# Decoder block on eight cores: batch 0's tokens loaded first, a shorter logistic series, the norm's ratio on VectorE, and new orders of work

**Profile.** One profiled execution on the slowest core, in us unless ns is written; L12 is line 12 of the kernel. 1 busy time (PEld: TensorE's weight loads), 2 busy tenths in 40 slices (PEclk: granted clock), 3 DMA queues, 4 the chain that ended last, 5 costly groups with the idle time before them and its releaser, 6 DMA issues.

```text
span 296.5 us, 5457 instructions; the slowest of 8 cores (292.5 to 296.5 us)
## 1 busy us (share of the span) xinstructions
PE 257.3 (87%) x1924; PEld 195.7 (66%) x1924; DVE 225.1 (76%) x615; ACT 197.6 (67%) x312; POOL 81.3 (27%) x232
## 2 busy tenths in 40 slices
PE   3853985196899999999989988999999999999994
PEld 2431741174546689866657865678888777888883
DVE  1498986896998999979779989989986861384333
ACT  3136696866985799667987758588996389417530
POOL 4200587301564126131512161251101005110000
PEclk9979597579999999999999999999999999999999
DMA  5999964000001100000030010000000100001001
GB/s 149 307 314 334 311 99 63 0 0 1 2 2 17 19 2 1 2 0 1 2 32 7 1 38 0 2 2 0 1 2 0 38 1 2 2 0 39 0 0 35
DMA packets 22476, 13.56 MB, mean 46 GB/s; under 512 B 17777, under 2 KB 21297, under 8 KB 21938
## 3 DMA queue, kind: packets, MB, share of 16 engines
q1 hardware_dynamic: 22450, 13.23, 16.7%
HBM read 12.18 MB, written 1.05 MB: 45 GB/s over the span
## 4 chain that ended last, share of the span: by engine, by line
PE 66%; DVE 16%; ACT 9%; issue 4%; DMA 3%; POOL 1%; SPq 0%; DVEq 0%; POOLq 0%; ACTq 0%
PE ps L1214 20%; PE ps L1205 11%; PE ps L1194 5%; PE ps L1029 4%; PE ps L997 3%; DVE q_pad L1877 3%; PE ps L979 3%; DMA x_all<-in_x 3%; PE ps L1064 2%; PE ps L1020 2%; PE ps L1085 2%; DVE prod_sb L812 2%; PE ps L1133 2%; PE ps L1124 2%; PE ps L1054 2%
## 5 line engine op out<-in xcount | busy, mean ns | idle before, releaser
L1214 PE MATMUL ps<-moe_sb,relu_sb 128*128 128x256 f32 x288 | 66.7, 381 | 1.2 <-ACT relu_sb L1412 0.9
L1214 PEld LDWEIGHTS ps<-moe_sb,relu_sb 128*128 128x128 f32 x288 | 53.2, 190 | 9.4 <-ACT relu_sb L1412 1.3
L1984 DVE SCALAR_TENSOR_TENSOR x_all<-ps,gate,x_all 128x256 f32<-128x256 f32 x64 | 27.9, 477 | 17.3 <-PE ps L1214 17.1
L1542 POOL TENSOR_SCALAR_AFFINE_SELECT probs<-probs 128x256 f32<-128x256 f32 (+1 forms) x48 | 25.3, 538 | 48.5 <-ACT probs L1267 46.8
L1877 DVE TENSOR_REDUCE q_pad<-ps 128x2 f16<-128x512 f32 (+1 forms) x48 | 29.4, 687 | 3.0 <-PE ps L979 2.8
L1205 PE MATMUL ps<-y_hi,moe_sb 128*128 128x256 f16 x192 | 28.9, 273 | 0.0
L1409 ACT ACTIVATE relu_sb<-ps,moe_back 128x512 f32<-128x512 f32 x27 | 18.5, 685 | 14.1 <-PE ps L1205 10.8
L1267 ACT ACTIVATE probs<-ps 128x512 f32<-128x512 f32 x48 | 24.8, 601 | 3.0 <-PE ps L979 3.0
L1412 ACT ACTIVATE relu_sb<-relu_sb 128x512 f32<-128x512 f32 x36 | 22.7, 630 | 1.1
L1267 ACT ACTIVATE q_t<-ps 128x1024 f16<-128x1024 f16 x16 | 16.1, 1029 | 9.7 <-PE ps L1020 9.7
L1205 PEld LDWEIGHTS ps<-y_hi,moe_sb 128*128 128x128 f16 x192 | 18.2, 98 | 3.1 <-issue 0.6
(11 more groups left out here) (219 smaller groups left out, 555.6 us busy)
## 6 DMA issues: line engine op xcount, KB each, us to landing
moe_sb<-in_moe_t SPq DMA_DIRECT2D x2, 2304.0 KB, 18.8
probs<-in_w_t SPq DMA_DIRECT2D x2, 1024.0 KB, 10.6
ctx_all<-in_ctx_in SPq DMA_DIRECT2D x4, 256.0 KB, 7.0
x_all<-in_x SPq DMA_DIRECT2D x4, 256.0 KB, 13.2
v_all<-in_ctx_in SPq DMA_DIRECT2D x8, 128.0 KB, 4.8
out_x<-x_all SPq DMA_DIRECT2D x4, 256.0 KB, 2.2
wkv_sb<-in_wkv_t SPq DMA_DIRECT2D x1, 512.0 KB, 8.3
b_sb<-in_b SPq DMA_DIRECT2D x1, 512.0 KB, 6.8
```

Source lines behind the costliest of these rows:

```text
L1214: last = mm(down_ps[:, t * 256:(t + 1) * 256], relu_sb[:, g % HIDDEN_BUFFERS, m, t * 128:(t + 1) * 128], moe2_sb[:, m, at:at + 256], start ...
L1542: g.affine_select(out=diagonal, in_=diagonal, compare_op=ALU.is_ge, fill=0.0, base=0, pattern=[[0, len(heads)], [1, 128]], channel_multipl ...
L1984: last = v.scalar_tensor_tensor(sums, down_ps[:, n * 256:(n + 1) * 256], w, sums, ALU.mult, ALU.add)
```

**Starting point.**

| what | value |
|---|---|
| time, median of 3 runs | 297.75 us (297.67 to 297.97) |
| the profiled execution's own time | 298.44 us |
| its span, slowest core (all: 292.5 to 296.5) | 296.5 us |
| TensorE busy | 257.3 us, 87% |
| VectorE busy | 225.1 us, 76% |
| ScalarE busy | 197.6 us, 67% |
| GpSimd busy | 81.3 us, 27% |
| chain that ended last | PE 66%, DVE 16%, ACT 9%, issue 4%, DMA 3%, POOL 1% |
| moved by DMA | 13.56 MB |

**Task.**

```python
x = x + tanh(g_xattn[0]) * L0_xattn(layernorm(x), ctx)   # spectral attention, below
x = x + tanh(g_ffn[0])   * L0_ffn(layernorm(x))          # 256 -> 1024 -> 256, activations to 8 bits, weights to -1, 0, 1
x = x + tanh(g_xattn[1]) * L1_xattn(layernorm(x), ctx, ctx)  # causal softmax attention, 16 heads
x = x + tanh(g_ffn[1])   * L1_ffn(layernorm(x))          # 8 experts (top 2 weigh) and a shared one

def L0_xattn(query, memory):
    s = sigmoid(norm(query, axis=-1))
    for _ in range(10):
        s = 3.9 * s * (1.0 - s)                          # the logistic series
    q = query * (1.0 + 0.1 * (s[..., None] - 0.5))
    q = q * (1.0 + 0.1 * wave[None, :, None])            # wave: constants, one for each token
    Q, K, V = q @ Wq.T + bq, mem @ Wk.T + bk, mem @ Wv.T + bv   # mem = memory * constant
    # fft over the tokens, two quaternion products, inverse fft, real part
    return ifft(hamilton(hamilton(fft(Q) * filt, fft(K) * filt), fft(V) * filt)).real
```

**Modification.** Batch 0's tokens are loaded ahead of its context and the DFT matrix. The series is carried as u = -3.9 s, for which a step is u (u + 3.9), one operation on VectorE and two on GpSimd, where it took two and three. The product of wave and 1/sqrt(var + eps) is taken apart from the series. VectorE forms var / (var + eps) with a reciprocal, and GpSimd takes its square root first and 1/sqrt(var + eps) second, with one semaphore for each. All four lists are reordered; of three of them the parts up to batch 0's softmax attention are shown. Spin1, a pair of matmuls that nothing reads, goes.

```diff
 ORDER_PE = """
 a0 ctx
 w1 spin0
-a0 proj_kv keys dft proj_q
+a0 proj_kv keys dft
+p0 ident
+a0 proj_q nyquist
 p0 wsum
-a0 nyquist
 a1 ctx
 h0 inverse
-a1 proj_kv keys
+a1 proj_kv
 f0 int1_T ffn1_0 ffn1_1 int2_T ffn2
-a1 dft
-w1 spin1
-a1 proj_q
-p0 ident
-b0 mask0 query_T0 query_T1 mask1 mask2 max0 max1 max2
+a1 keys dft proj_q
+b0 query_T0 mask0 mask1
 a1 nyquist
-b0 mask3
+b0 query_T1 max0 max1 mask2 max2
...
 ORDER_ACT = """
-a0 split ctx sig proj_kv keys
-p0 small
-a0 dft proj_q
-p0 sums
+a0 sig split ctx proj_kv keys dft proj_q
+p0 small sums
 a0 nyquist
-p0 round0 round1 round2
 a1 split
-p0 round3
+p0 round0
 a1 ctx
-p0 ternary0 ternary1 ternary2
+p0 round1 round2 round3 ternary0 ternary1
+f0 centre int1
 a1 sig
-f0 centre
+f0 int1_T gelu0
 a1 proj_kv
-f0 int1 int1_T gelu0 gelu1
-a1 keys
-p0 ternary3
-f0 int2 int2_T
-p0 ssq0
-a1 query dft
+f0 gelu1 int2
+p0 ternary2 ternary3
+f0 int2_T
+a1 query keys dft
+a2 split
 b0 qpad
...
 ORDER_DVE = """
 p0 warm
-a0 split stats
+a0 stats split sig
 p0 bias ident
-a0 sig logistic0 logistic1 logistic2 query proj_kv
-k0 kv_mat
-p0 small
-k0 kv_re
+a0 logistic0 logistic1 logistic2 query proj_kv
+k0 kv_mat kv_re
 a0 proj_q
 k0 kv_im
-h0 q_mat ham0 ham1 ham2
+h0 q_mat ham0 ham1
+p0 small
+h0 ham2 ham3
 p0 wsum
-h0 ham3 spectrum
-a1 stats split
-p0 clip0 clip1 clip2
+h0 spectrum
+a1 stats
+p0 clip0 clip1
 h0 x1
-f0 centre
-a1 sig
-f0 int1
+f0 centre int1
+p0 clip2
+a1 split sig
+f0 ffn1_0
+a1 proj_kv
+f0 amax0 ffn1_1
+k1 kv_mat
 p0 clip3
-a1 proj_kv
-f0 ffn1_0 amax0 ffn1_1
-k1 kv_mat
 f0 amax1 int2
...
-        VE_A, RSTD_A, SD, NRM, EXPN, ONE_E, SIG, OMS, RS, MOD, ROWS, SHIFT = (st_a[:, n] for n in range(12))
+        VE_A, RSTD_A, RATIO, NRM, EXPN, ONE_E, SIG, OMS, WAVED, MOD, ROWS, SHIFT = (st_a[:, n] for n in range(12))
...
-                eng.tensor_scalar(OMS[:, n], SIG[:, n], -1.0, 1.0, ALU.mult, ALU.add)
-                link(eng.tensor_scalar(RS[:, n], SIG[:, n], LOGISTIC_R, None, ALU.mult))
-                link.mark(eng.tensor_tensor(SIG[:, n], RS[:, n], OMS[:, n], ALU.mult))
+                if series == 0:
+                    eng.tensor_tensor(WAVED[:, n], RSTD_A[:, n], per_batch(wave_sb[:, :], g), ALU.mult)
+                    eng.tensor_scalar(OMS[:, n], SIG[:, n], -1.0, 1.0, ALU.mult, ALU.add)
+                    link(eng.tensor_scalar(SIG[:, n], SIG[:, n], -LOGISTIC_R * LOGISTIC_R, None, ALU.mult))
+                else:
+                    link(eng.tensor_scalar(OMS[:, n], SIG[:, n], LOGISTIC_R, None, ALU.add))
+                link.mark(eng.tensor_tensor(SIG[:, n], SIG[:, n], OMS[:, n], ALU.mult))
             if r == 2:
                 link.settle()
-                link(eng.tensor_scalar(MOD[:, n], SIG[:, n], 0.1, 1.0 - 0.05, ALU.mult, ALU.add))
-                eng.wait_ge(s_wave_in, 16)
-                link(eng.tensor_tensor(MOD[:, n], MOD[:, n], per_batch(wave_sb[:, :], g), ALU.mult))
-                last = eng.tensor_tensor(ROWS[:, n], MOD[:, n], RSTD_A[:, n], ALU.mult)
+                link(eng.tensor_scalar(MOD[:, n], SIG[:, n], -0.1 / LOGISTIC_R, 1.0 - 0.05, ALU.mult, ALU.add))
+                last = eng.tensor_tensor(ROWS[:, n], MOD[:, n], WAVED[:, n], ALU.mult)
...
+            load_tokens(0)
             load_context(0)
             load(dft_sb[:], dft, s_dft_in)
-            load_tokens(0)
             load(wkv_sb[:], wkv_t, s_wkv_in)
...
                 if name == "stats":
                     n = STAT_GROUPS[it]
-                    link_s.start(it)
                     pool.wait_ge(s_stats_a, it + 1)
-                    link_s(g.tensor_scalar(VE_A[:, n], mv_a[:, n, :, 1], EPS, None, ALU.add))
-                    g.tensor_tensor(RSTD_A[:, n], VE_A[:, n], per_batch(powers[:, 0, :], it), ALU.pow)
-                    link_s(g.tensor_tensor(SD[:, n], mv_a[:, n, :, 1], per_batch(powers[:, 1, :], it), ALU.pow))
-                    g.tensor_tensor(NRM[:, n], SD[:, n], RSTD_A[:, n], ALU.mult).then_inc(s_cols_a, 1)
+                    g.tensor_tensor(NRM[:, n], RATIO[:, n], per_batch(powers[:, 1, :], it), ALU.pow).then_inc(s_cols_a, 1)
+                    g.tensor_tensor(RSTD_A[:, n], VE_A[:, n], per_batch(powers[:, 0, :], it), ALU.pow).then_inc(s_rstd, 1)
                 elif name.startswith("logistic"):
                     r = int(name[8:])
                     if first(it):
                         return
                     if r == 0:
                         pool.wait_ge(s_sig, it + 1)
+                        pool.wait_ge(s_rstd, it + 1)
+                        pool.wait_ge(s_wave_in, 16)
...
 
                 n = STAT_GROUPS[0]
                 if r == 0:
+                    dve.wait_ge(s_rstd, 1)
+                    dve.wait_ge(s_wave_in, 16)
+                    v.tensor_tensor(WAVED[:, n], RSTD_A[:, n], per_batch(wave_sb[:, :], 0), ALU.mult)
                     dve.wait_ge(s_sig, 1)
                 for series in range(4 * r, min(4 * r + 4, LOGISTIC_STEPS)):
                     if series:
                         link_l.settle()
-                    link_l(v.tensor_scalar(OMS[:, n], SIG[:, n], -1.0, 1.0, ALU.mult, ALU.add))
-                    link_l.mark(v.scalar_tensor_tensor(SIG[:, n], SIG[:, n], LOGISTIC_R, OMS[:, n], ALU.mult, ALU.mult))
+                    if series:
+                        link_l.mark(v.scalar_tensor_tensor(SIG[:, n], SIG[:, n], LOGISTIC_R, SIG[:, n], ALU.add, ALU.mult))
+                    else:
+                        link_l(v.tensor_scalar(OMS[:, n], SIG[:, n], -1.0, 1.0, ALU.mult, ALU.add))
+                        link_l.mark(v.scalar_tensor_tensor(SIG[:, n], SIG[:, n], -LOGISTIC_R * LOGISTIC_R, OMS[:, n],
+                                                           ALU.mult, ALU.mult))
                 if r == 2:
                     link_l.settle()
-                    link_l(v.tensor_scalar(MOD[:, n], SIG[:, n], 0.1, 1.0 - 0.05, ALU.mult, ALU.add))
-                    dve.wait_ge(s_wave_in, 16)
-                    link_l(v.tensor_tensor(MOD[:, n], MOD[:, n], per_batch(wave_sb[:, :], 0), ALU.mult))
-                    v.tensor_tensor(ROWS[:, n], MOD[:, n], RSTD_A[:, n], ALU.mult).then_inc(s_rows_first, 1)
+                    link_l(v.tensor_scalar(MOD[:, n], SIG[:, n], -0.1 / LOGISTIC_R, 1.0 - 0.05, ALU.mult, ALU.add))
+                    v.tensor_tensor(ROWS[:, n], MOD[:, n], WAVED[:, n], ALU.mult).then_inc(s_rows_first, 1)
 
             def stage_a(it, name):
                 if name.startswith("logistic"):
...
                     for b in range(n.start, n.stop):
                         for t in range(TILES):
                             last = v.bn_aggr(mv_a[:, b, t, :], bn_a[:, b, t, :])
-                    last.then_inc(s_stats_a, 1)
+                    link_a(last)
+                    link_a(v.tensor_scalar(VE_A[:, n], mv_a[:, n, :, 1], EPS, None, ALU.add))
+                    link_a(v.reciprocal(RATIO[:, n], VE_A[:, n]))
+                    v.tensor_tensor(RATIO[:, n], RATIO[:, n], mv_a[:, n, :, 1], ALU.mult).then_inc(s_stats_a, 1)
                 elif name == "sig":
                     dve.wait_ge(s_expn, it + 1)
                     n = STAT_GROUPS[it]
...
```

More of the change, by code:

```diff
@@ L86 @@
 w1 spin0
-a0 proj_kv keys dft proj_q
+a0 proj_kv keys dft
+p0 ident
+a0 proj_q nyquist
 p0 wsum
-a0 nyquist
 a1 ctx
 h0 inverse
-a1 proj_kv keys
+a1 proj_kv
 f0 int1_T ffn1_0 ffn1_1 int2_T ffn2
-a1 dft
-w1 spin1
-a1 proj_q
-p0 ident
-b0 mask0 query_T0 query_T1 mask1 mask2 max0 max1 max2
+a1 keys dft proj_q
+b0 query_T0 mask0 mask1
 a1 nyquist
-b0 mask3
+b0 query_T1 max0 max1 mask2 max2
 a2 ctx
-b0 max3 shift0 mask4 max4 mask5 exp0 max5 exp1 exp2 shift1
+b0 mask3 max3 shift0 mask4 max4 mask5 exp0 max5 exp1 exp2 shift1
 a2 proj_kv
@@ L111 @@
 a2 proj_q
-f1 ffn1_0
+f1 ffn1_0 ffn1_1
 a2 nyquist
+b0 moe
 a3 ctx
-b0 moe
-f1 ffn1_1
-e0 up0 up1
 b0 logits
-e0 up2 up3 up4 down0
+e0 up0 up1 up2 up3
 f1 int2_T
-e0 up5
+e0 up4
 f1 ffn2
-e0 down1 down2
-p0 norms
[L125 to L130, removed]
+e0 down0 down1 down2 up5 down3
+h2 inverse
+b1 query_T0 mask0 mask1 query_T1 mask2 max0 max1 max2
+e0 up6 up7
+b1 mask3 max3
+p0 norms
+b1 shift0 mask4 mask5 max4 exp0 max5 exp1
 e0 down4
@@ L135 @@
 b1 exp3 mix0 exp4 exp5
-f2 ffn1_0 ffn1_1
+f2 ffn1_0
 e0 down6
+f2 ffn1_1
 b1 mix1 heads
-a3 proj_kv keys
-e0 down7
-a3 dft
+a3 proj_kv keys dft
 f2 int2_T
@@ L146 @@
 a3 proj_q
-e0 up8
+e0 up8 down7 down8
+b2 query_T0 mask0 query_T1 mask1 max0 max1
 a3 nyquist
[L149 to L154, removed]
+e1 up0
+b2 mask2 max2 mask3 max3 mask4 mask5 shift0 max4
+e1 up1
+b2 exp0 max5
 e1 up2
+b2 exp1 exp2 shift1
+e1 down0 down1
 b2 exp3 mix0
-e1 down1
+e1 down2
 h3 inverse
 b2 exp4 exp5
-e1 up3 down2
+e1 up3 up4
 b2 mix1
-e1 up4
+e1 up5
 b2 heads
 f3 int1_T
[L165 to L169, removed]
+e1 up6
+f3 ffn1_0 ffn1_1
+e1 down3 down4 down5
 b2 moe
-e1 down6 down7
+e1 up7 down6 down7
 f3 int2_T
@@ L178 @@
 e2 down0
-b3 query_T0 query_T1 mask0 mask1 mask2 max0 max1 max2 mask3 max3
```

(197 more changed lines are left out.)

**After the run.** Run time went down by 1.2%.

The changed kernel took 295.2 us in the median of six executions (293.74 to 315.98), the kernel before 297.86 us; the ratio is 0.988 with a 95% interval of 0.9842 to 0.9918.

A forecast was written before the change was run, and what follows sets the result against it. The start was taken as bound by latency, the rest from about 74 us by TensorE. 3 us from batch 0's earlier arrival plus 1.2 us from ScalarE's orders, less 0.3 us in the body, gave 293.9 us, range 290.8 to 297.3.

The forecast's parts named there:

- what the start keeps: Start up to batch 0's attention: 3 us from loads and series plus 1.2 us from ScalarE's orders, 4.2 us in all.
- what the later lists do: New orders in the body, the full stretch: taken as neutral, with 0.3 us lost to them.
- The start is bound by latency and the rest by TensorE: Whole kernel: TensorE often idles before about 74 us, then is busy nine tenths or more of nearly every slice.
- Tokens near 5 us, DFT matrix near 7 us: Loads at the start: tokens land 4.3 us sooner than 9.26 us; DFT matrix, there at 5.01 us before, moves to third place.
- the context's arm: Start: context's transform (3.78 us), a copy, key and value projection (3.70 us) end last, near 15.5 us.
- The hamilton products 3 us earlier: VectorE at the start: raw keys and values taken up near 15.5 us, not 18.68 us; 3 us survive.
- hidden behind VectorE's products: Query's transform on TensorE at the start: any speedup is covered by the keys' and values' products.
- The faster rate: Query's transform, now directly behind the keys on TensorE, may not take 3.66 us; counted as hidden.
- That makes the query tokens ready some 6.5 us sooner: Query's arm at the start: 4.3 us from tokens, 1.8 us from nine operations fewer, about 0.6 us from ratio and product.
- The gain that survives is 3 us: Start: with the context's arm ending last, 3 us of the query's gain remain, 1 us at the pessimistic landing.
- ScalarE's reordering worth 1 to 1.5 us: ScalarE before batch 0's centring: one ternary cast and some clips go behind, context's split ahead of rounding; 1 to 1.5 us.

**Why the prediction was right, and where it was wrong.**

The forecast was 293.9 us, and the measured time is 294.55 us (295.2 us over all six executions). Main cause of the gain: batch 0 reaches its softmax attention 3.7 us earlier (68.25 us for 71.93 us in the median core of the traced executions), since the new load order, the new lists and the new series shorten the same latency-bound start. In the time neither lists nor series do it alone: with the old lists put back the kernel took 299.5 us, with the old series and norm put back 298.4 us, for 298.1 us before. The load order adds 1.8 us: with the old one put back the kernel took 296.4 us.

The nearness of the sum is in part luck. It took 4.2 us for the start and lost 0.3 us behind it, 3.9 us in all. Measured in the median core of the traced executions, the start won 4.4 us up to batch 0's centring, of which 3.7 us were left at its first maximum, and the stretch behind it won 1.1 us; of these 4.8 us some 3.6 us are seen in the time. Two terms were wrong, what the start keeps (0.5 us too much) and what the later lists do (1.4 us too little), and one was missing, what is lost on the way from the spans to the time (1.2 us); they nearly cancelled.

- The start is bound by latency and the rest by TensorE: right. From batch 0's first maximum to the end every traced core of the kernel before takes 223.0 to 223.2 us, whatever its start, and its span follows from when it gets there.
- Tokens near 5 us, DFT matrix near 7 us: they landed at 3.92 and 7.51 us in the slowest core. That the context's arm (its transform and the projection to keys and values) then ends last was right in six of eight cores, where VectorE waited up to 1.72 us for ScalarE's half of the keys and values. In the slowest core the arm ended later than the 15.5 us forecast, at 16.5 us: the matrix came 0.5 us later than estimated, and the projection took 4.40 us, not 3.70.
- The hamilton products 3 us earlier: 28.40 to 25.41 us in the compared cores. Right in size, but not by the context's arm alone. That arm gave 2.05 us. The other 0.94 us came nearly all from the query's transform and projection, which the forecast called hidden behind VectorE's products. In the kernel before they weren't: VectorE waited 0.85 us for them, with the transform at 3.66 us behind 3.69 us of idle time. Directly behind the keys it took 1.95 us, and the wait was gone. The faster rate was foreseen, its worth put at nothing.
- "That makes the query tokens ready some 6.5 us sooner" (its terms add up to 6.7): they came 3.7 us sooner (14.30 us for 18.03). VectorE's list has the addition on the bias ahead of the series, and it waited until 10.62 us for a load, with the series' start value ready at 8.8 us. In this core it cost nothing in the end, as TensorE took up the query only at 17.20 us, after the keys.
- "The gain that survives is 3 us": the step that failed is the one behind it, that the shorter series is hidden once the context's arm ends last. With the old series and norm put back the kernel took 3.8 us more, and 3.2 us of these are there in the cores that weren't at a low clock. VectorE's list is one queue, in which batch 0's keys and values stand behind the series (1.1 us at the hamilton products), and GpSimd runs a series too, for batches 1 to 3, with batch 0's scale of the second quantisation right behind it (3.0 us late in all). In the changed kernel that series ends at 50.7 us and the scale starts at 50.81; in the kernel before there were 1.5 us to spare, so the chain shown for it doesn't hint at GpSimd. The Trainium skill, "PSUM — Partial Sum Buffer", section "Engine vs sequencer instructions", calls the queues of ScalarE, VectorE and GpSimd strict FIFO; by that rule a term hidden behind one arm still delays all that stands behind it on its engine, and the traces agree.
- ScalarE's reordering worth 1 to 1.5 us: centring comes 4.2 us earlier for 3.0 us at the hamilton products, so 1.2 us. Right, and it is the lists': with the old ones put back 13.7 us lie between the two steps in the median core, and 12.5 us with the new ones. But 0.7 us of it are lost again behind the centring, as GpSimd has nothing to spare there: at the scale of the second quantisation 3.9 us are left in the median core, and 3.7 us at the first maximum.
- The later lists neutral, with 0.3 us lost: missed. The stretch from the first maximum to the end fell from 223.0 to 221.9 us, and with old later lists it was 223.4 to 223.9 us; in the time that comparison shows only 0.25 us (294.8 for 294.55 us), which its interval doesn't part from nothing.
- What the forecast had no term for is that the time is that of the slowest of eight cores, and that a core can lose 2 to 4 us to a low clock in the inverse and the next projection. With the old lists the median core was 0.85 us faster than before and the kernel no faster, because the slowest core was at 297.6 us in the median execution, for 296.1 us. With matmuls added to the old lists it could be traced: in three of eight cores the granted clock was 0.50 from the inverse's second half through the next projection, which took 6.4 us and not 3.67, and those cores ended 4 us after the others. With the old series put back the slowest core met the same (5.87 us for 3.70). In the changed kernel one core of the 40 in five executions met it and lost 1.9 us; there the next batch's keys no longer stand ahead of batch 0's transposes. The Trainium skill, "TensorE: Matmul & The Clock Gate", section "Part 1: The HAM clock gate", knows two states of the clock, 1.2 and 2.4 GHz; here the granted clock of 0.50 and the nearly doubled durations (2.07 for 1.13 us) agree. What makes it rare in the changed kernel wasn't tested.

Over all executions that count, the median core is 4.25 us shorter and the slowest 4.35 us (291.75 for 296.1 us), and 3.3 us (against its own six executions of the kernel before) to 3.6 us (against 21 later ones) arrived in the time. Most of that isn't the low clock's: before, 57 of 168 core spans lie at a granted clock of 0.954 or less, with a median of 295.9 us, and the others have 294.2 us; in the changed kernel one of 40 does, and the others have 290.5 us, 3.7 us less. What doesn't arrive lies between the slowest span and the time (1.75 us before, 3.05 us in the changed kernel's first four executions, 1.94 us in a later one), and what makes that part up stays open.

**What to carry to other kernels.**

When several engines work through fixed lists, a term that is off the critical arm is not hidden until what stands behind it in its own list is looked at, on every engine that runs the same code. In a start bound by latency, order and arithmetic should be tried together: here each half alone gave nothing in the time, though at batch 0's first maximum the traced median core was 2.1 us earlier with the new series and loads alone, 0.9 us with the new lists and loads alone, and 3.7 us with all of it. With eight cores and one time, look at the spread of the spans and their granted clocks before the median; a step that waits for a matmul at half clock in one core of eight can take the gain of the other seven.

**What the runs showed of the hardware.**

- A power by GpSimd of 128 x 6 values took 1.3 to 1.9 us and one of 128 x 2 values 0.70 us, where VectorE's reciprocal of the same 128 x 6 took 0.19 us.
- With the tokens issued first, they had landed by 3.92 us; issued third, 1 us later, they were waited for until 9.28 us in the slowest core and 7.75 us in the median one. One microsecond in the list of loads cost 3.8 to 5.4 us at the landing, with two loads of 256 KB ahead of them and more issued behind.
- Two cores of one execution with the same program, the same idle time of 1.86 and 1.87 us ahead of the same matmuls and 0.94 us between their starts went on at different clocks, 0.50 and 1.00. The four matmuls right behind the idle time still took 1.10 us in both, and the fall came some 1 us after they had begun.
